# First group's weights as plain rows for TensorE, a second block buffer, and rotary tables on GpSimd

**Trace summary.** How to read it: one execution, slowest core, us unless ns; L and a number is a source line. 1 busy time by engine, 2 the same in 40 slices (tenths; PEclk the granted TensorE clock), 3 DMA queues, 4 the chain that set the end, 5 groups by cost and what they waited for, 6 DMA issues and landing times.

```text
span 1548.6 us, 26991 instructions
## 1 busy us (share of the span) xinstructions
PE 1485.0 (96%) x8792; PEld 1269.1 (82%) x8792; DVE 1208.1 (78%) x2700; ACT 866.8 (56%) x2260; POOL 878.9 (57%) x1231
## 2 busy tenths in 40 slices
PE   6699999989999999999999999999999999999997
PEld 4588888778888888888888888888888888888885
DVE  5688887778778887788788888878788888777865
ACT  2322232356666666666666666666666666666641
POOL 1111343256666666766676676667666766676521
PEclk9899999999999999999999999999999999999999
DMA  8988765222212221222122222212221222211102
GB/s 184 230 169 173 171 137 148 80 83 72 79 55 71 69 77 57 72 68 71 57 81 71 69 68 75 71 55 73 80 69 57 74 74 59 88 57 50 41 27 82
DMA packets 169701, 133.37 MB, mean 86 GB/s; under 512 B 119187, under 2 KB 128787, under 8 KB 169563
## 3 DMA queue, kind: packets, MB, share of 16 engines
q1 hardware_dynamic: 152098, 97.56, 23.9%
q0 software_dynamic: 16464, 33.85, 7.4%
q10 hardware_dynamic: 1000, 0.23, 0.1%
HBM read 107.47 MB, written 7.34 MB: 74 GB/s over the span
## 4 chain that ended last, share of the span: by engine, by line
PE 86%; SPq 5%; ACT 2%; issue 2%; DVE 2%; POOL 1%; DMA 1%; POOLq 0%; DVEq 0%
PE ps_t L932 14%; PE ps_o L746 11%; PE ps_o L748 11%; PE ps_o L747 10%; PE ps_b L746 5%; PE ps_b L748 5%; PE ps_b L747 5%; PE ps_q L748 4%; PE ps_q L747 4%; PE ps_q L746 4%; PE ps_a L746 3%; PE ps_a L747 3%; PE ps_a L748 3%; SPq L454 2%; PE ps_a L795 2%
## 5 line engine op out<-in xcount | busy, mean ns | idle before, releaser
L1418 ACT ACTIVATE sm<-sm,mn 128x640 f32<-128x640 f32 x256 | 211.4, 826 | 233.6 <-DVE mn L1908 227.1
L1784 DVE TENSOR_TENSOR pT_lo<-ps_t,pT_hi 128x512 fp32r<-128x512 f32 x320 | 220.2, 688 | 114.5 <-ACT pT_hi L1341 101.5
L629 POOL DMA_INDIRECT kraw<-in_L_cond_k_cache_dram,idx_a x200 | 197.4, 987 | 89.2 <-issue 75.7
L1341 ACT ACTIVATE pT_hi<-ps_t 128x512 fp32r<-128x512 f32 x320 | 188.5, 589 | 85.1 <-PE ps_t L932 82.2
L629 POOL DMA_INDIRECT vraw<-in_L_cond_v_cache_dram,idx_a x200 | 198.6, 993 | 59.6 <-issue 59.3
L932 PE MATMUL ps_t<-ident,sm 128*128 128x128 f32 x1280 | 196.4, 276 | 3.5 <-DVE sm L1920 1.5
L932 PEld LDWEIGHTS ps_t<-ident,sm 128*128 128x128 f32 x1280 | 148.7, 141 | 51.6 <-DVE qT_lo L1784 17.5
L646 POOL TENSOR_TENSOR z<-pairs_p,zl 128x128 f32<-128x128 f32 x160 | 57.9, 402 | 193.6 <-DVE pairs_p L1637 193.6
L746 PE MATMUL ps_o<-wo_lo,oT_hi 128*128 128x512 f32 x256 | 118.0, 461 | 12.4 <-ACT kvown L1345 10.8
L746 PE MATMUL ps_o<-pT_lo,v_hi 128*128 128x512 f32 x320 | 129.8, 405 | 0.0
L748 PE MATMUL ps_o<-pT_hi,v_hi 128*128 128x512 f32 x320 | 125.5, 392 | 0.0
(11 more groups left out here) (257 smaller groups left out, 4305.6 us busy)
## 6 DMA issues: line engine op xcount, KB each, us to landing
fv<-st SPq DMA_DIRECT2D x128, 128.0 KB, 2.4
tab<-tab_scratch SPq DMA_DIRECT2D x64, 256.0 KB
wblk<-n_L_attn_weight_qkv_dram SPq DMA_DIRECT2D x32, 384.0 KB
wpraw<-_L_attn_weight_proj_dram SPq DMA_DIRECT2D x8, 1024.0 KB, 5.6
mask<-mask_scratch SPq DMA_DIRECT2D x64, 128.0 KB
wtile<-in_L_cond_Wq_dram SPq DMA_DIRECT2D x28, 256.0 KB
wtile<-in_L_cond_Wo_dram SPq DMA_DIRECT2D x28, 256.0 KB
kraw<-in_L_cond_k_cache_dram,idx_a POOLq DMA_INDIRECT x200
```

The costliest lines, as they stand in the source:

```text
L629: pool.indirect_dma_start(raw[:, par, c, :], None, rows_d, bass.IndirectOffsetOnAxis(idx[:, k:k + 1].bitcast(U32), 0)).then_inc(arrived[pa ...
L1341: act.activation(dst, src, ACT.Copy).then_inc(t_hi, 1)
L1418: act.activation(sm[:, h, :], sm[:, h, :], ACT.Exp, bias=mn[:, h:h + 1], scale=-1.0, accum_out=den[:, h:h + 1]).then_inc(e_done, 1)
L1784: dve.tensor_tensor(lo, src, hi.bitcast(F32), ALU.subtract).then_inc(t_lo, 1)
```

**Timings so far.**

| | before |
|---|---|
| time, median of 3 runs | 1540.57 us (1540.3 to 1542.01) |
| profiled execution | 1550.29 us, its span 1548.6 us |
| TensorE matmul busy | 1485.0 us, 96% of the span |
| VectorE busy | 1208.1 us, 78% |
| ScalarE busy | 866.8 us, 56% |
| GpSimd busy | 878.9 us, 57% |
| stretch 17 to 45 us: PE busy, granted clock, DMA share | 22.88 us of 28, 0.88, 0.91 |
| stretch 45 to 69 us | 13.88 us of 24, 0.79, 0.99 |
| stretch 69 to 99 us | 26.64 us of 30, 0.94, 0.72 |
| stretch 99 to 130 us | 30.71 us of 31, 1.00, 0.98 |

**Reference program.**

```python
lora = einsum('bnr,bor->bno', einsum('bni,bri->bnr', x, B[ids]), A[ids])      # rank 16
# 8 key groups of 4 heads; the sequence axis here is the 8 adapters
qkv  = einsum('sbh,ph->sbp', lora, weight_qkv)     # 8 groups of (4 q + k + v) x 128 rows, 512 columns
attn = softmax(causal(q k^T / sqrt(128)))
x    = x + einsum('sbe,he->sbh', attn v, weight_proj)
# second stage: queries, keys, values of x by Wq, Wk, Wv; RMS norm with q_norm_w, k_norm_w
t1, t2 = t[..., :64], t[..., 64:]
rope = concatenate([t1 * cos - t2 * sin, t2 * cos + t1 * sin])   # cos, sin of (cache_len + position) * inv_freq
scores = where(key_position < cache_len, q k^T / sqrt(128), -1e30)  # paged cache of 512 keys and 128 own
# softmax, values, Wo, then a linear layer with two of eight low-rank experts per token
```

**Change tried.** The first group's weights come as one load of plain rows into `wraw`, and TensorE transposes them, with ScalarE copying the result to `wT[0]`. The second group's blocks have a buffer of their own, `wblk_second`, on the addresses of `z`, `st` and (formerly) `maskall`; its load is issued at once, and VectorE turns it before the first group's subtractions. The load of the third group's blocks follows as soon as `wraw` is free, ahead of the tables' stores. The turns of the third group stand at the start of the second group's pass, all four together, followed by the masks, which lie on the addresses of `tabs`, and their stores come after the first scatter. GpSimd makes the rotary tables. The adapters' products go to another bank.

```diff
--- before.py
+++ after.py
@@ -69,7 +69,7 @@
 
 
         wraw = at("wraw", [P, 6, HID], F32, 148)
-        wblk = at("wblk", [P, NC_, 24, 32], F32, 148)
+        wblk = [at("wblk", [P, NC_, 24, 32], F32, 148), at("wblk_second", [P, NC_, 24, 32], F32, 108)]
         wpraw = [at("wpraw0", [P, HG, HID], F32, 172), at("wpraw1", [P, HG, HID], F32, 12)]
         wpT_hi = at("wpT_hi", [P, HG, HID], F32R, 20)
         wpT_lo = at("wpT_lo", [P, HG, HID], F32R, 160)
@@ -102,7 +102,7 @@
         turns2 = at("turns2", [P, N, 64], F32, 102)
         sin_t = at("sin_t", [P, N, 64], F32, 104)
         cos_t = at("cos_t", [P, N, 64], F32, 106)
-        maskall = at("maskall", [P, N, CACHED], BF16, 108)
+        maskall = at("maskall", [P, N, CACHED], BF16, 184)
         freqs = at("freqs", [P, 64], F32, 180)
         qn_b = at("qn_b", [P, P], F32, 180.25)
         kn_b = at("kn_b", [P, P], F32, 180.75)
@@ -111,6 +111,7 @@
         rden = at("rden", [P, N * HG], F32, 181.875)
         tabs = at("tabs", [P, N, 4, P], F32, 184)
         keyidx = at("keyidx", [P, CACHED], F32, 202.5)
+        minus_w = at("minus_w", [P, 2, 64], F32, 204.5)
 
         x2T_hi = at("x2T_hi", [P, NC_, N, P], F32R, 0)
         x2T_lo = at("x2T_lo", [P, NC_, N, P], F32R, 16)
@@ -229,9 +230,14 @@
         tab_out = sem("tab_out")
         idx_ok = sem("idx_ok")
 
-        wq_in = sem("wq_in")
+        wq_in = [sem(f"wq_in{i}") for i in range(2)]
+        tab_ok = sem("tab_ok")
+        minus_ok = sem("minus_ok")
+        mask_ok = sem("mask_ok")
         wp_in = [sem(f"wp_in{i}") for i in range(2)]
         w_turned = sem("w_turned")
+        w_full = sem("w_full")
+        w_done = sem("w_done")
         p_full = sem("p_full")
         p_hi = sem("p_hi")
         p_lo = sem("p_lo")
@@ -366,11 +372,10 @@
             return ps_b[:, (n % 2) * HID + 2 * P:(n % 2) * HID + 3 * P]
 
         LATE_DMAS = 3 + E
-        TB_ALL = 32
         TB_ANGLES = 16
 
 
-        T_FIRST = ["P0", "P1", "P2", "P3"]
+        T_FIRST = ["W0", "W1", "W2", "W3", "W4", "W5", "P0", "P1", "P2", "P3"]
         T_BOTH = ["Z0", "Z1", "P0", "P1", "Z2", "P2", "P3", "Z3", "Z4"]
         T_LAST = ["C0", "C1", "C2", "C3", "C4", "Z0", "C5", "Z1", "Z2", "Z3", "Z4"]
         T_RING = ([(0, m) for m in T_FIRST] + [(i, m) for i in range(1, G) for m in T_BOTH] +
@@ -382,6 +387,8 @@
         def t_freed(i, name):
 
             kind, j = name[0], int(name[1])
+            if kind == "W":
+                return w_done, j + 1
             if kind == "P":
                 return p_lo, HG * i + j + 1
             if kind == "Z":
@@ -451,24 +458,25 @@
             def load_w(g):
                 blocks = w_qkv[g * 6 * P:(g + 1) * 6 * P, :].rearrange("(k b) (c i a) -> i b c k a", b=32, c=NC_, i=4)
                 for i in range(4):
-                    sp.dma_start(wblk[32 * i:32 * i + 32, :, :, :],
-                                 blocks[i]).then_inc(wq_in, 16)
+                    sp.dma_start(wblk[1 if g == 1 else 0][32 * i:32 * i + 32, :, :, :],
+                                 blocks[i]).then_inc(wq_in[g % 2], 16)
 
             def load_wp(g):
                 sp.dma_start(wpraw[g % 2][:], w_proj[:, g * QW:(g + 1) * QW].rearrange("(t p) e -> p t e", p=P)
                              ).then_inc(wp_in[g % 2], 16)
 
-            load_w(0)
-            load_wp(0)
+            sp.dma_start(wraw[:], w_qkv[0:6 * P, :].rearrange("(t p) o -> p t o", p=P)).then_inc(wq_in[0], 16)
             sp.wait_ge(id_in, 16)
             for n in range(N):
                 a_id = sp.value_load(id_sb[0:1, n:n + 1], min_val=0, max_val=7)
                 sp.dma_start(aall[:, n, :, :],
                              lora_a[bass.ds(a_id, 1), :, :].rearrange("a (j p) r -> (a p) j r", j=NC_)
                              ).then_inc(lora_in, 16)
+            load_wp(0)
+            load_w(1)
             load_wp(1)
-            sp.wait_ge(w_turned, 4)
-            load_w(1)
+            sp.wait_ge(w_done, 6)
+            load_w(2)
 
             def load_tables(n, par):
                 sp.dma_start(tab[:, par, :, :].rearrange("p a d -> p (a d)"), tab_d[n]).then_inc(tab_in[par], 16)
@@ -498,22 +506,22 @@
 
             for g in range(G):
                 if g == 0:
-                    sp.wait_ge(tb, TB_ALL)
+                    sp.wait_ge(tab_ok, 8)
                     for n in range(N):
                         sp.dma_start(tab_d[n], tabs[:, n, :, :].rearrange("p a d -> p (a d)")).then_inc(tab_out, 16)
-                        sp.dma_start(mask_d[n], maskall[:, n, :]).then_inc(tab_out, 16)
                 if g >= 1 and g + 2 < G:
-                    sp.wait_ge(w_turned, 4 * (g + 2))
+                    sp.wait_ge(w_turned, 4 * (g + 1))
                     load_w(g + 2)
                 for h in range(HG):
                     scatter(g, h)
                 if g + 2 < G:
-                    if g == 0:
-                        sp.wait_ge(w_turned, 8)
-                        load_w(2)
                     load_wp(g + 2)
+                if g == 0:
+                    for n in range(N):
+                        sp.wait_ge(mask_ok, n + 1)
+                        sp.dma_start(mask_d[n], maskall[:, n, :]).then_inc(tab_out, 16)
                 if g == G - 2:
-                    sp.wait_ge(w_turned, 4 * G)
+                    sp.wait_ge(w_turned, 4 * (G - 1))
                     sp.dma_start(wraw[:, 0:HG, :], wq[0:QW, :].rearrange("(t p) i -> p t i", p=P)
                                  ).then_inc(w0_in, 16)
                     sp.dma_start(wraw[:, HG, :], wk[0:P, :]).then_inc(w0_in, 16)
@@ -630,12 +638,27 @@
                                             bass.IndirectOffsetOnAxis(idx[:, k:k + 1].bitcast(U32), 0)
                                             ).then_inc(arrived[par], 16)
 
+            pool.wait_ge(sin_ok, 2)
+            pool.wait_ge(small_in, 64)
+            for which, w in ((0, qn_b), (2, kn_b)):
+                pool.tensor_scalar(minus_w[:, which // 2, :], w[:, 64:128], -1.0, None, ALU.mult).then_inc(minus_ok, 1)
+            pool.wait_ge(minus_ok, 2)
+            for which, w in ((0, qn_b), (2, kn_b)):
+                for half in range(2):
+                    wh = w[:, 64 * half:64 * half + 64].unsqueeze(1).broadcast_to([P, N, 64])
+                    pool.tensor_tensor(tabs[:, :, which, 64 * half:64 * half + 64], cos_t[:], wh, ALU.mult
+                                       ).then_inc(tab_ok, 1)
+                pool.tensor_tensor(tabs[:, :, which + 1, 0:64], sin_t[:],
+                                   minus_w[:, which // 2, :].unsqueeze(1).broadcast_to([P, N, 64]), ALU.mult
+                                   ).then_inc(tab_ok, 1)
+                pool.tensor_tensor(tabs[:, :, which + 1, 64:128], sin_t[:],
+                                   w[:, 0:64].unsqueeze(1).broadcast_to([P, N, 64]), ALU.mult).then_inc(tab_ok, 1)
+
             def z_products(g, s):
 
                 if s == 0:
                     pool.wait_ge(prob, 4 * (g + 1))
                     if g == 0:
-                        pool.wait_ge(tab_out, 32 * N)
                         pool.wait_ge(zl_done, 1)
                     else:
                         pool.wait_ge(zt_full, 5 * g)
@@ -649,6 +672,8 @@
             for g in range(G):
                 for s in range(N):
                     z_products(g, s)
+                if g == 3:
+                    pool.wait_ge(tab_out, 32 * N)
                 if g in (3, 4):
                     gather(k_rows, kraw, kg_in, idx_a, g - 3, g - 3)
                 if g in (5, 6):
@@ -769,6 +794,11 @@
                     mm = pe.transpose(ps_t[pos % 2][:, c * P:(c + 1) * P], src, ident[:])
                 return mm
 
+            def w_group(t):
+                if t == 0:
+                    pe.wait_ge(wq_in[0], 16)
+                ring(0, f"W{t}", [wraw[:, t, c * P:(c + 1) * P] for c in range(NC_)]).then_inc(w_full, 1)
+
             def p_group(g, h):
                 if h == 0:
                     pe.wait_ge(wp_in[g % 2], 16 * (g // 2 + 1))
@@ -785,8 +815,10 @@
                 ring(G, f"C{t}", [wraw[:, t, c * P:(c + 1) * P] for c in range(NC_)]).then_inc(w0_full, 1)
 
             def fold(g, t):
-                if t == 0:
-                    pe.wait_ge(w_turned, 4 * (g + 1))
+                if g == 0:
+                    pe.wait_ge(w_done, t + 1)
+                elif t == 0:
+                    pe.wait_ge(w_turned, 4 * g)
                 if g >= 1 and t == 0:
                     pe.wait_ge(fo_lo, HG * (g - 1) + 3)
                 if g >= 1 and t == 4:
@@ -857,19 +889,24 @@
             pe.wait_ge(bt_done, 1)
             for h in range(2):
                 for c in range(NC_):
-                    mm = pe.matmul(ps_a[:, h * HID:(h + 1) * HID], bselT[:, c, :],
+                    mm = pe.matmul(ps_b[:, h * HID:(h + 1) * HID], bselT[:, c, :],
                                    xT[:, c, 4 * h:4 * h + 4, :].rearrange("p n b -> p (n b)"),
```

(59 more changed lines are left out.)

**Effect.** About level: a run takes 0.48% less time than it did.

| | before | changed |
|---|---|---|
| median of 7 runs | 1540.3 us (1535.82 to 1542.38) | 1533.24 us (1531.48 to 1534.35) |
| ratio | | 0.9952, 95% interval 0.9938 to 0.9967 |
| span of the profiled execution | 1548.6 us | 1530.3 us |

The change makes the kernel 7.1 us faster by the medians and 7.4 us by the ratio, whose interval reaches from 5.1 to 9.5 us. The two profiled spans lie further apart, 18.3 us, and must not be read as the gain: the profiled execution of before took 1550.29 us, some 10 us over its own median.

What follows compares the result with a forecast made beforehand. TensorE was taken to bound the kernel almost everywhere; 2.8 us at the first output product plus 5.8 in group two, 8.6, less 0.6 in the first group, net 8.0, gave 1532.5 us, range 1527.5 to 1538.0.

Steps and rivals of the forecast that it cites:

- Time won before 99 us reaches the end whole: First stage: TensorE's groups follow without a gap from about 99 us, so only the first two groups matter.
- 2.8 us at the first output product: First group's results: first output product at 66.3 us against 69.1, as the second group's blocks are turned early.
- 5.8 in the second group: Second group: 36.5 us against a later group's 30.7; the 5.8 us of stalls, with VectorE awaiting blocks, would go.
- 0.6 in the first: First group: 0.6 us charged for TensorE's transposes between the folds with ScalarE's copies; VectorE, without tables, subtracts sooner.
- Two limits: First output product: VectorE's transposes, masks and two subtractions until about 65 us; scatter issued up to 2 us later.
- The third group's blocks could be asked for near 39 us: Load once first-group weights leave the plain buffer; blocks should have landed when VectorE is free at about 57 us.
- The way to the other side: Second group's blocks land near 45 us instead of 35, delaying first-group subtractions; kernel near 1544 us; slower given 0.06.

**Why the prediction was right, and which of its terms was off.**

The kernel went from 1540.3 to 1533.24 us, 0.9952 of its time (0.9938 to 0.9967). The main cause is that the second group no longer waits for the third group's weight blocks. Before, all blocks shared one buffer, the third group's were asked for only behind the first group's scatter, and they landed at 73.8 us, when VectorE had already stood for 2.1 us; TensorE then ran dry for 3.4 us, and its granted clock was 0.50 from 79 to 81 us. With that load left out of the kernel before, the third group computing on the second group's blocks and with as much work, the time fell by 4.2 us (2.6 to 5.7); the ratio gives the whole change 7.4. The second cause is the early turn of the second group, VectorE's transposes of its blocks: put back behind the softmax, they left 0.9981 instead of 0.9952, a difference of 4.5 us with wide intervals. The two figures come from different kernels and do not add up.

The first of these does not come by the second buffer alone. Given only that, with the turn still behind the softmax, the kernel before took 1.0003 of its time: its wait for the blocks went, and the scatter, issued 8.7 us later behind the earlier load, took it back. In the changed kernel it was issued 7.6 us sooner than there: 3.7 us because the third group's load began and ended sooner, and 3.9 because fewer stores stood ahead of it. That the masks' stores were moved behind the scatter accounts for the second by the issue times; it was not run alone. With plain rows undone alone the changed kernel took 1542.5 us, 1.0014 of before, since the second group's blocks landed at 44.2 us instead of 35.5 and the first group waited for them. The Trainium skill, on the page "DMA: Bandwidth & Descriptors", section "Specifications", names 512 bytes as the least transfer for the full rate. The blocks come in pieces of 128 bytes, 12,288 a group, and the traces agree in direction, though rows and blocks also differ in the number of DMAs: with rows the adapters' loads, next in the queue, were issued from 5.42 us on instead of 20.51, and the second group's blocks behind them landed 8.7 us sooner.

Point by point:

- "Time won before 99 us reaches the end whole" was borne out. A mark that both traces pass, the fold of the fourth weight group, comes at 124.02 us instead of 129.97, 5.95 us sooner, and the groups behind it keep their pace of 30.72 us. The medians give 7.1, and the interval (5.1 to 9.5) holds both.
- The sum, 2.8 us at the first output product and 5.8 in the second group less 0.6 in the first, gave 8.0. That the medians came within 0.9 of it is in part luck, for at the marks the same terms came to 5.95. In that one trace of the changed kernel the products with the adapters' B were 1.5 us slower than in the trace of before, which would close the gap; it is not shown that they do. From the fourth fold to the end the changed kernel and six that differ from it or from the kernel before in one part each took 1406.3 to 1410.0 us, and so single traces do not place the last 1 or 2 us. The one trace of before took 1418.6 us there, and TensorE was busy 9 us less between 400 and 1300 us than in any of the others; the cause of that is open.
- The first output product was put at 66.3 us and came at 67.39. Two limits were named, VectorE's transposes, masks and two subtractions until about 65, and the scatter, issued up to 2 us later than before, and both fell close together, as forecast. VectorE's chain came last: it was free for the turn at 58.38 instead of about 57, the masks took 4.40 us instead of 3.25, and the subtractions ended at 66.9 and 67.5. TensorE idled 2.30 us until the first of them. (The terms 57, 3.55 and 3.25 give 63.8, where the prediction wrote 63.5.) The scatter was issued from 53.29 to 64.83 and, by an estimate from its 2.3 us to landing, was there near 67.1.
- The 5.8 us of stalls in the second group are the term that was mis-sized: 4.16 us were won. The wait for the blocks went whole, but the group still took 32.33 us, not 30.72. TensorE was busy all through it; what was lost is clock. It had idled from 64.7 to 67.0 us for VectorE, its granted clock was 0.78 from 67 to 69 us and 0.50 from 69 to 71, and matmuls of 512 columns took 0.63 us instead of 0.40. With the turn put back behind the softmax the granted clock of 69 to 71 us was 1.00 and the group took 30.74 us. The prediction counted the steady pace at full clock right behind a gap.
- The first group was to cost 0.6 us. The softmax ended 1.7 us later in the changed kernel, but 1.5 of it is the adapters' products, 10.07 us instead of 8.57, which the change moves only to another bank and which took 8.57 to 10.07 us from one trace to the next. In the kernel with the third group's load put back behind the scatter, where they took 8.57, the softmax ended 0.3 us later than before. There the folds were done 1.8 us later than before, with the transposes between them, and VectorE, no longer held by tables and masks, took nearly all of it up.
- The third group's blocks could be asked for near 39 us and would be there in time: so it was (40.08, and VectorE did not wait), but so early a load was not needed. With that load put back behind the scatter the kernel took 0.9951, as much as the changed one. There the scatter itself came sooner, at 44.97, and the load with it: blocks issued from 56.31 to 63.40 were in time for 67.39.
- The way to the other side, second group's blocks that land near 45 us and hold up the first group, priced at 1544 us, did not happen (35.5 us), and it is real. With the first group by blocks they landed at 44.2 us and the kernel took 1542.5.

**What to carry to other kernels.**

A second buffer alone may not remove a wait at a shared buffer, if all loads go through one queue: a load moved ahead pushes back what stood there, and here the next transfer on the path took back all of the gain. Count the queue's issue times in order, first to last, and put stores that nobody awaits behind transfers that somebody does. And where a stall is priced from the steady pace of later groups, do not take that pace right behind a gap: TensorE may come back at the lower clock, which cost some 1.6 us here. It need not: with the second buffer alone it idled 2.70 us ahead of 74.15 and was granted 1.00 from 73 to 77 us.

**What the runs showed of the hardware.**

- VectorE's masks and GpSimd's products slow each other. The eight masks (float32 in, bfloat16 out, all in SBUF) took 3.25 us with GpSimd idle, in the kernel before and in the two made from it. In the changed kernel and three made from it they ran beside GpSimd's products `z` and took 4.27 to 4.46 us, and those 20 products 8.68 to 8.70 us instead of 7.23 to 7.26. In the kernel whose second group was turned after the softmax the masks began 0.5 us before the last of the products was done; they took 3.54 us and the products 7.23, as its timeline shows:

```profile
57.49 7.23 POOL L670 TENSOR_TENSOR z<-pairs_p,zl 128x128 f32<-128x128 f32 x20 [24.81 <-DVE pairs_p L1668]
...
64.25 3.54 DVE L1595 TENSOR_SCALAR maskall<-keyidx,len_f 128x512 bf16<-128x512 f32 x8
```

  The Trainium skill, on "SBUF — State Buffer", section "SBUF: two separate sides", says that VectorE, in a mode that uses both ports or with two inputs in SBUF, and GpSimd share a pair of ports, which one locks for a whole instruction while the other waits. That both engines' times grow agrees with it; in which mode the masks ran no trace here shows. The block transposes show none of it: four took 3.56 us with GpSimd idle and 3.55 beside its products.
- The rotary tables' eight products (128x512, float32) took 9.8 us on GpSimd (about 1.25 us each) and 4.9 us on VectorE. GpSimd had nothing else to do then; with the tables back on VectorE the kernel took 0.9960 instead of 0.9952, no difference that can be told.
- TensorE's granted clock is 0.50 at the start of the adapters' products in every trace, and when it rises differs: the same 16 matmuls took 8.57 to 10.07 us in eight traces. A difference of 1.5 us at one mark between two single profiles is by itself no evidence of a change's effect.
